# A three-layer field-interaction kernel: one static order across layers and chunks, fewer split tiles, other dense batches

**Profile.** One profiled execution on the slowest core, in us unless ns is written; L12 is line 12 of the kernel. 1 busy time (PEld: TensorE's weight loads), 2 busy tenths in 40 slices (PEclk: granted clock), 3 DMA queues, 4 the chain that ended last, 5 costly groups with the idle time before them and its releaser, 6 DMA issues.

```text
span 1347.8 us, 13078 instructions
## 1 busy us (share of the span) xinstructions
PE 1220.5 (91%) x4272; PEld 794.0 (59%) x4272; DVE 1211.8 (90%) x933; ACT 841.9 (62%) x960; POOL 1031.7 (77%) x519
## 2 busy tenths in 40 slices
PE   0699999999999999999999999999999999999987
PEld 0356656655666666666566666666655656666654
DVE  1699999999999999999999999999999999999980
ACT  1376666667666667766666766666676665677651
POOL 7777877887787788778788778878887878874450
PEclk9899999999999999999999999999999999999996
DMA  6884566654456765445665445566544566554300
GB/s 161 163 153 95 97 122 128 123 108 105 85 99 124 128 126 94 97 92 107 127 127 117 95 88 102 115 129 128 107 95 92 97 124 129 115 106 93 68 1 1
DMA packets 79215, 143.64 MB, mean 107 GB/s; under 512 B 45474, under 2 KB 50842, under 8 KB 74923
## 3 DMA queue, kind: packets, MB, share of 16 engines
q1 hardware_dynamic: 68019, 139.62, 51.4%
q0 software_dynamic: 10240, 2.64, 2.2%
q10 hardware_dynamic: 888, 0.55, 0.3%
HBM read 138.50 MB, written 4.26 MB: 106 GB/s over the span
## 4 chain that ended last, share of the span: by engine, by line
PE 52%; POOL 18%; ACT 12%; DVE 10%; issue 6%; DMA 1%; ACTq 0%; DVEq 0%; POOLq 0%
PE acc L477 18%; POOL zl L318 15%; PE acc L488 10%; PE acc L490 10%; PE acc L489 10%; ACT zh L577 8%; DVE zs L385 7%; ACT hb L580 4%; POOL xg L310 3%; DVE zl L395 2%; DVE zd L390 2%; PE misc L511 1%; PE misc L506 1%; PE misc L505 1%; DMA lx<-x_rows 1%
## 5 line engine op out<-in xcount | busy, mean ns | idle before, releaser
L318 POOL TENSOR_TENSOR zl<-zs,zh 128x1536 fp32r<-128x1536 f32 x192 | 669.4, 3495 | 205.1 <-ACT zh L577 204.1
L488 PE MATMUL acc<-zh,ws 128*128 128x512 f32 (+1 forms) x1024 | 456.6, 446 | 80.2 <-DVE zl L395 72.1
L477 PE MATMUL acc<-zp,wp 128*128 128x512 f32 (+1 forms) x960 | 441.6, 596 | 21.4 <-DVE zp L380 21.4
L310 POOL DMA_INDIRECT xg<-in_table,index x320 | 360.7, 1127 | 75.4 <-issue 67.0
L489 PE MATMUL acc<-zl,ws 128*128 128x512 f32 (+1 forms) x1024 | 405.3, 396 | 0.0
L490 PE MATMUL acc<-zh,ws 128*128 128x512 f32 (+1 forms) x1024 | 405.2, 396 | 0.0
L577 ACT CAST zh<-zd 128x1024 fp32r<-128x1024 f32 (+1 forms) x224 | 227.3, 1015 | 222.5 <-DVE zd L390 221.3
L385 DVE TENSOR_TENSOR zs<-xa,hb 128x1536 f32<-128x1536 f32 x192 | 335.7, 1749 | 7.0 <-ACT hb L580 6.5
L577 ACT CAST zh<-zs 128x1536 fp32r<-128x1536 f32 x192 | 283.5, 1476 | 69.8 <-DVE zs L385 63.3
L580 ACT ACTIVATE hb<-acc,bias 32x512 f32<-32x512 f32 (+1 forms) x384 | 248.4, 647 | 112.9 <-PE acc L490 106.8
L488 PEld LDWEIGHTS acc<-zh,ws 128*128 128x128 f32 (+1 forms) x1024 | 192.9, 188 | 196.6 <-issue 85.5
(11 more groups left out here) (32 smaller groups left out, 173.0 us busy)
## 6 DMA issues: line engine op xcount, KB each, us to landing
xa<-x_rows SPq DMA_DIRECT2D x124, 640.0 KB, 17.1
ly<-x_rows SPq DMA_DIRECT2D x93, 320.0 KB
lx<-x_rows SPq DMA_DIRECT2D x93, 160.0 KB
xg<-in_table,index POOLq DMA_INDIRECT x320, 6.2
x_rows<-xt SPq DMA_DIRECT2D x64, 40.0 KB, 1.7
xa<-x_rows SPq DMA_DIRECT2D x8, 320.0 KB, 7.7
wt<-in_wt SPq DMA_DIRECT2D x2, 512.0 KB, 23.6
zp<-in_w SPq DMA_DIRECT2D x1, 960.0 KB, 6.8
```

The lines of the kernel that those rows point to most:

```text
L310: nc.gpsimd.indirect_dma_start(xg[:, c % K, m, :], None, io["table"], bass.IndirectOffsetOnAxis(index[:, c, m:m + 1].bitcast(U32), 0)).the ...
L318: nc.gpsimd.tensor_tensor(zl[:, slot, 0:op.tiles], zs[:, n % POOL_RING, 0:op.tiles], zh[:, slot, 0:op.tiles].bitcast(F32), ALU.subtract).t ...
L477: last = nc.tensor.matmul(out, wp[layer][:, at + j, :], zp[0:rows, n % PLAIN_RING, j, :], start=(first and j == 0), stop=(final and j == o ...
L488: nc.tensor.matmul(out, low, zhj, start=(first and j == 0), stop=False)
```

**Old kernel.**

| | us |
|---|---|
| profiled execution, own time | 1349.65 |
| its span | 1347.8 |
| TensorE matmul busy | 1220.5 (91%) |
| VectorE busy | 1211.8 (90%) |
| ScalarE busy | 841.9 (62%) |
| GpSimd busy | 1031.7 (77%) |

**Reference program.**

```python
e = jnp.stack([tbl_f[ids[:, f]] for f in range(39)], axis=1)      # (1024, 39, 16), 39 gathers
h = e
for i, S in enumerate([128, 128, 128]):                           # three layers, fp32
    Wr = Ws[i].reshape(39, h.shape[1], S)
    out = relu(einsum('bfd,bgd,fgs->bsd', e, h, Wr) + bs[i][None, :, None])
    h, direct = (out[:, :64], out[:, 64:]) if i < 2 else (None, out)
    outs.append(direct)
z = sum(concatenate(outs, axis=1), axis=-1)                       # (1024, 256)
h = relu(concatenate([z, dense_ctx], 1) @ W_top1 + b_top1)        # 272 -> 512
h = relu(h @ W_top2 + b_top2)                                     # 512 -> 256
y = h @ W_top3                                                    # 256 -> 1
```

**Modification.** Each engine gets one list of (op, chunk ahead) for a step, which runs across the borders of layers and chunks, and a number is kept for each list (`CAST_NO`, `POOL_LOW_NO`, `DVE_LOW_NO`, `HB_NO`). In layer 2 D5 and D6 become plain and F4 shrinks from 3 tiles to 2: split tiles fall from 32 to 28 of 47. The three layers of a chunk share one accumulator. Dense batches have seven chunks (224 columns) and the last four (128 columns); the last batch has a bank for each of its seven pieces, and its first four pieces wait for no copy. The last two pieces of the batch before it follow the last chunk. Two weight stages move from `zp` and `wt12` to the second buffer of `xa`. The loop that ends the diff is ScalarE's order of a step; the lists above it are those of VectorE's products, the casts, the low parts and TensorE.

```diff
-BATCH_CHUNKS = 8
+BATCH_CHUNKS = 7
+BATCH_FIRST = (0, 7, 14, 21, 28, CHUNKS)
...
-F4, P4, D4, D5 = Op("plain", 0, 0, 3), Op("pool", 0, 3, 3), Op("dve", 0, 6, 2), Op("dve", 0, 8, 2)
-P5, P6, D6, F5 = Op("pool", 1, 0, 3), Op("pool", 1, 3, 3), Op("dve", 1, 6, 2), Op("plain", 1, 8, 2)
+F4 = Op("plain", 2, 0, 0, 2)
+P4 = Op("pool", 2, 0, 2, 3)
+D4 = Op("dve", 2, 0, 5, 2)
+D5 = Op("plain", 2, 0, 7, 3)
+P5 = Op("pool", 2, 1, 0, 3)
+P6 = Op("pool", 2, 1, 3, 3)
+D6 = Op("plain", 2, 1, 6, 2)
+F5 = Op("plain", 2, 1, 8, 2)
...
-PRODUCTS = ((D0, FA, FB, FC), (P1, D1, P2, F1, D2, P3, D3, F2), (F4, P4, D4, P5, D5, P6, D6, F5))
-MATMULS = ((FA, FB, FC, D0), (D1, P1, F1, P2, D2, F2, D3, P3), (F4, D4, P4, D5, P5, F5, D6, P6))
+PRODUCTS = ((D2, 0), (F2, 0), (P3, 0), (D3, 0), (FC, 1), (D0, 1), (FA, 1), (FB, 1), (P4, 0), (F4, 0), (D5, 0),
+            (D4, 0), (P5, 0), (F5, 0), (P6, 0), (D6, 0), (D1, 1), (P1, 1), (F1, 1), (P2, 1))
+CASTS = ((P1, 0), (P2, 0), (D2, 0), (P3, 0), (D3, 0), (D0, 1), (P4, 0), (P5, 0), (D4, 0), (P6, 0), (D1, 1))
+POOL_LOWS = ((P6, -1), (P1, 0), (P2, 0), (P3, 0), (P4, 0), (P5, 0))
+DVE_LOWS = ((D2, 0), (D3, 0), (D0, 1), (D4, 0), (D1, 1))
+MATMULS = ((P3, 0), (FC, 1), (FA, 1), (FB, 1), (D0, 1), (D5, 0), (F4, 0), (F5, 0), (P4, 0), (P5, 0), (D4, 0),
+           (D6, 0), (P6, 0), (D1, 1), (F1, 1), (P1, 1), (P2, 1), (D2, 1), (F2, 1), (D3, 1))
+READS = ((3, "straight", 1, 2, 0, "summed"), ("straight", 3, 1, "summed", 0, 2))
...
+        def mlp_bank(m, piece):
+            bank = (*hb, zd[:, 0], zd[:, 1], acc[CHUNKS % ACC_RING], misc)[piece] if m == BATCHES - 1 else misc
+            return bank[:, 0:(BATCH_FIRST[m + 1] - BATCH_FIRST[m]) * B]
...
-            def matmuls(layer, c, op):
-                out = acc[no % ACC_RING][:]
-                if first and no >= ACC_RING:
-                    pe.wait_ge(acc_copied, no - ACC_RING + 1)
+            def matmuls(c, op):
+                out = acc[c % ACC_RING][:]
+                if first and layer > 0:
+                    pe.wait_ge(acc_read[layer - 1], len(READS[layer - 1]) * (c + 1))
+                if first and layer == 0 and c >= ACC_RING:
+                    pe.wait_ge(acc_read[2], c - ACC_RING + 1)
...
+            for c in STEPS:
+                summed0(c)
+                high(c, P1)
+                high(c, P2)
+                high(c, D2)
+                summed2(c - 1)
+                high(c, P3)
+                high(c, D3)
+                high(c + 1, D0)
+                maps_straight(2, c)
+                maps_turned(2, c, 3)
+                maps_turned(2, c, 1)
+                if (c, 1) in MLP_AT:
+                    mlp(*MLP_AT[c, 1])
+                summed1(c)
+                high(c, P4)
+                maps_turned(2, c, 0)
+                maps_turned(2, c, 2)
+                maps_turned(1, c + 1, 3)
+                high(c, P5)
+                high(c, D4)
+                copy_xt(c + 2)
+                maps_straight(1, c + 1)
+                high(c, P6)
+                maps_turned(1, c + 1, 1)
+                maps_turned(1, c + 1, 2)
+                if (c, 3) in MLP_AT:
+                    mlp(*MLP_AT[c, 3])
+                maps_turned(1, c + 1, 0)
+                high(c + 1, D1)
```

More of the change, by code:

```diff
@@ L58, with __init__ @@
-D0 = Op("dve", 0, 0, 2)
-FA, FB, FC = Op("plain", 0, 2, 2), Op("plain", 0, 4, 2), Op("plain", 0, 6, 1)
-L0_UV = {D0: (1, 1), FA: (0, 0), FB: (0, 2), FC: (1, 3)}
-PRODUCTS = ((D0, FA, FB, FC), (P1, D1, P2, F1, D2, P3, D3, F2), (F4, P4, D4, P5, D5, P6, D6, F5))
-MATMULS = ((FA, FB, FC, D0), (D1, P1, F1, P2, D2, F2, D3, P3), (F4, D4, P4, D5, P5, F5, D6, P6))
-SPLITS = [sum(op.tiles for op in ops if op.kind != "plain") for ops in PRODUCTS]
-PLAINS = [sum(op.tiles for op in ops if op.kind == "plain") for ops in PRODUCTS]
+    def __init__(self, kind, layer, half, tile0, tiles):
+        self.kind, self.layer, self.half, self.tile0, self.tiles = kind, layer, half, tile0, tiles
@@ new lines @@
+D0 = Op("dve", 0, 0, 0, 2)
+FA = Op("plain", 0, 0, 2, 1)
+FB = Op("plain", 0, 0, 3, 3)
+FC = Op("plain", 0, 0, 6, 1)
+P1 = Op("pool", 1, 0, 0, 3)
+D1 = Op("dve", 1, 0, 3, 2)
+P2 = Op("pool", 1, 0, 5, 3)
+F1 = Op("plain", 1, 0, 8, 2)
+D2 = Op("dve", 1, 1, 0, 2)
+P3 = Op("pool", 1, 1, 2, 3)
+D3 = Op("dve", 1, 1, 5, 2)
+F2 = Op("plain", 1, 1, 7, 3)
+F4 = Op("plain", 2, 0, 0, 2)
[4 more added lines that the diff above has]
+P6 = Op("pool", 2, 1, 3, 3)
@@ L66 @@
+SPLITS = [sum(op.tiles for op in ops if op.kind != "plain") for ops in LAYER_OPS]
+PLAINS = [sum(op.tiles for op in ops if op.kind == "plain") for ops in LAYER_OPS]
 SPLIT_AT = (0, SPLITS[0], SPLITS[0] + SPLITS[1])
@@ L77, in weight_places, with numbered, in_time @@
     return places
[L80 to L88, removed]
+WEIGHTS_AT = [weight_places(ops) for ops in LAYER_OPS]
+def numbered(order, kinds):
     places = {}
[L91 to L94, removed]
-    return places
+    for step in STEPS:
+        for op, ahead in order:
+            if op.kind in kinds and 0 <= step + ahead < CHUNKS:
+                places[op, step + ahead] = len(places)
+    return places
+def in_time(order, layer):
+    ahead = {op: (-n, place) for place, (op, n) in enumerate(order) if op.layer == layer}
+    return sorted(ahead, key=ahead.get)
 PLAIN_NO = numbered(PRODUCTS, ("plain",))
@@ L101 @@
 DVE_NO = numbered(PRODUCTS, ("dve",))
+CAST_NO = numbered(CASTS, ("pool", "dve"))
+POOL_LOW_NO = numbered(POOL_LOWS, ("pool",))
+DVE_LOW_NO = numbered(DVE_LOWS, ("dve",))
 USED_NO = numbered(MATMULS, ("plain", "pool", "dve"))
 PLAIN_OP = {n: key for key, n in PLAIN_NO.items()}
-SPLIT_OP = {n: key for key, n in SPLIT_NO.items()}
+POOL_OP = {n: key for key, n in POOL_NO.items()}
+DVE_OP = {n: key for key, n in DVE_NO.items()}
+CAST_OP = {n: key for key, n in CAST_NO.items()}
 PLAIN_RING, POOL_RING, SPLIT_RING, ACC_RING, HB_RING = 3, 2, 4, 2, 3
-def hb_no(layer, c, half):
-    return 2 * HALVES * c + HALVES * (layer - 1) + half
+PLAIN_TILES = max(op.tiles for op, _ in PRODUCTS if op.kind == "plain")
+MATMULS_OF = [in_time(MATMULS, layer) for layer in range(3)]
+HB_NO = {}
+for _step in STEPS:
+    for _layer, _half, _ahead in MAPS:
+        if 0 <= _step + _ahead < CHUNKS:
+            HB_NO[_layer, _step + _ahead, _half] = len(HB_NO)
+HB_MAPS = {n: key for key, n in HB_NO.items()}
 def build(nc, io):
@@ L243, in _, with products_done @@
         def _(sp):
[L244 to L248, removed]
+            def products_done(layer, c):
+                for op in LAYER_OPS[layer]:
+                    if op.kind == "plain":
+                        sp.wait_ge(plain_ready, PLAIN_NO[op, c] + 1)
+                    else:
+                        sp.wait_ge(split_product, SPLIT_NO[op, c] + 1)
             def load_l0(c):
@@ L304, in gather @@
             def gather(c, some):
-                if c >= CHUNKS:
+                if c not in range(CHUNKS):
                     return
@@ L313, in gather, with low @@
                     ).then_inc(gathered[c % K], 16)
[L315 to L318, removed]
+            def low(c, op):
+                if c not in range(CHUNKS):
+                    return
+                slot = CAST_NO[op, c] % SPLIT_RING
+                pool.wait_ge(high_ready, CAST_NO[op, c] + 1)
+                nc.gpsimd.tensor_tensor(zl[:, slot, 0:op.tiles], zs[:, POOL_NO[op, c] % POOL_RING, 0:op.tiles],
                                         zh[:, slot, 0:op.tiles].bitcast(F32), ALU.subtract).then_inc(pool_low, 1)
@@ L331, in _ @@
                 gather(c, range(GATHERS))
[L332 to L343, removed]
+            for c in STEPS:
+                low(c - 1, P6)
+                low(c, P1)
+                low(c, P2)
+                if c >= 0:
+                    gather(c + 3, range(0, 1))
+                low(c, P3)
+                if c >= 0:
+                    gather(c + 3, range(1, 9))
+                low(c, P4)
+                if c >= 0:
+                    gather(c + 3, range(9, 10))
+                low(c, P5)
         @block.vector
@@ L358, in _, with operands, product @@
                                         flat(ws[rows, 0, tiles]).bitcast(F32), ALU.subtract).then_inc(w_low, 1)
-            def operands(layer, c, op):
-                if layer == 0:
+            def operands(c, op):
+                if op.layer == 0:
                     u, v = L0_UV[op]
                     return lx[:, u:u + 1, :].to_broadcast([ROWS0, op.tiles, N]), ly[:, v:v + op.tiles, :]
-                maps = hb[hb_no(layer, c, op.half) % HB_RING]
+                maps = hb[HB_NO[op.layer, c, op.half] % HB_RING]
                 return xa[:, c % 2, op.tile0:op.tile0 + op.tiles, :], maps[:].unsqueeze(1).to_broadcast([P, op.tiles, N])
-            def product(layer, c, op):
-                rows = rows_of(layer)
-                if layer > 0:
+            def product(c, op):
+                if c not in range(CHUNKS):
+                    return
+                rows = rows_of(op.layer)
```

(138 more changed lines are left out.)

281 lines of the change are left out of this document (117 added, 164 removed).

**Forecast.** The prediction took VectorE to bound the kernel before, TensorE close behind, and TensorE to bound it after. From 1348.3 us it took 35 us in the middle and 12 us at the end: 1301 us, range 1276 to 1325 us.

**Outcome.** The edit saved 5.2% of the run time.

The changed kernel took 1278.03 us (1277.81 to 1278.98), beside 1349.01 us for the kernel before on the same chip: a ratio of 0.9476 (95% interval 0.9459 to 0.9492), 71 us less. The forecast of 1301 us lay 23 us too high, and the time fell near the low end of its range (1276 to 1325 us).

A forecast was written before the change was run, and what follows sets the result against it.

The forecast's parts named there:

- VectorE bounds the kernel before: Middle stretch: VectorE busy 37.6 us of a 39.6 us chunk, about 35.2 us after dropping two low parts.
- ScalarE loses two casts: Each chunk in the middle: ScalarE does two casts less, while GpSimd's six subtractions stay; no time was given for it.
- The new orders fill TensorE's idle time: Middle: new orders put layer 0 and plain tiles where TensorE waits, removing most of its 2.1 us idle a chunk.
- A step of 38.5 us: Middle: TensorE, at 38.1 us or less with plain tiles, becomes the bound; step about 38.5 us, saving 35 us.
- 12 us at the end: From last layer-2 matmul to copy of y, 27 us: half-wide matmuls and a bank per piece take 12 us off.
- The feared wait on the shared accumulator: Layer 2's first matmul waits for six reads of layer 1's: 3.7 us a step, kernel about 1385 us; slower chance 0.09.

**Why the prediction was right, and where its reasons were wrong.**

**The main cause.** Four tiles of layer 2 made plain, with everything else as it was, took the kernel from 1350 to 1295.67 us: 54 of the 71 us. They did it by shortening a loop of waits whose length was the step: a cast and a low part left it, and TensorE's part lost a tile. In the kernel before, one turn of the chain that ended last reads (start, duration, what):

```profile
892.09 0.50 PE acc L488
...
901.92 4.29 PE acc L477 x10
...
915.42 0.23 PE misc L462 x2
...
915.73 0.04 ACT xt L566
...
916.00 0.77 ACT zh L577
...
917.50 0.64 ACT hb L580
...
918.16 1.02 ACT zh L577
...
919.21 0.06 DVE zl L395
...
920.35 1.76 DVE zs L385
...
922.18 1.49 ACT zh L577
...
923.75 3.49 POOL zl L318
...
927.38 0.95 POOL xg L310
928.35 3.51 POOL zl L318
...
931.90 0.50 PE acc L488
```

It comes back to the same matmul after 931.90 - 892.09 = 39.8 us. TensorE's part ends with the transposes at 915.65; the other 16.3 us go through ScalarE (copy, cast of P6, maps, cast of D6), VectorE (D6's low part, which ends at 920.35, then the next chunk's first product), ScalarE again and two subtractions of GpSimd. Between 918.16 and 920.35 stand the cast and the low part of D6, 2.2 us, which a plain D6 doesn't have; F4 with two tiles instead of three takes another 0.86 us out of TensorE's part. An estimate from these rows is 39.8 - 2.2 - 0.9 = 36.7 us. It is too low: in the chain of the run told next, ScalarE's other maps and the copy for a sum stand in D6's place ahead of the next cast. With the plain tiles and two dummy copies on ScalarE in each chunk, one of them inside the loop, the chain measured 38.7 us from that matmul back to itself, so some 37.7 us without the copy.

That is just below what TensorE has to do in a step with a dense piece (37.8 us), and 21 of the 32 steps have one. So TensorE becomes the bound there: the step measured 37.79 us with the plain tiles alone, TensorE busy for 596.65 us of 600. In the steps without a piece (37.7 us) it still waits for a low part (TensorE's timeline of that run: start, duration, instruction, idle before):

```profile
231.85 0.50 PE L486 MATMUL acc<-zh,ws 128*128 128x512 f32 x1 [1.32 <-DVE zl L395]
```

That a loop and not an amount of work set the step is also shown in the kernel before itself: with nothing changed but its transposes, three split tiles earlier on TensorE, it took 1335.56 us, 12 us less. What each of the four tiles brought was not tried one by one.

**"VectorE bounds the kernel before": wrong, and the step that failed.** The forecast read it from 37.6 us of work in a step of 39.6 us. Two subtractions of 1.18 us, put back on VectorE in each chunk where the low parts had stood, brought it to 591.50 us busy of 600 and cost 2.8 us (1298.46 against 1295.67 us). What a low part was worth came from its place: D6's stands in the loop above, D5's does not. The Trainium skill, "Perfetto Trace Analysis", section "Identifying the Most-Contended Engine", says that the engine with the highest occupancy is to be optimized first, and judges TensorE by other measures than its busy time. By it VectorE, 95% busy in the middle, comes first; here the measurement differs, for work put back on VectorE to 99% busy cost next to nothing.

**"ScalarE loses two casts", told in passing: half a cause, by its place.** Two copies of 1 us on ScalarE, put where the casts of D5 and D6 had stood, cost 22.7 us (1318.35 us); ahead of layer 0's cast, where ScalarE waits some 4 us anyway, they cost nothing (1294.89 us). Even of the first two only the one in D6's place stands in the loop; the other fills ScalarE's wait for the transposes.

**"The new orders fill TensorE's idle time": true in the result, small in the sum.** With the plain tiles there and the old batches kept, the new orders took the kernel from 1295.67 to 1290.04 us. A step without a dense piece fell from 37.72 to 36.95 us; one with a dense piece stayed (37.81 and 37.82 us), since there TensorE's own work leaves nothing to gain. With 32 split tiles, in the arrangement that I tried, the new orders made a longer loop, 41.15 us, and a slower kernel, 1392.11 us; another arrangement was not tried.

**A step of 38.5 us: mis-sized, 37.4 us measured.** The forecast took TensorE's work from its busy time (37.5 us) and added 0.65 us for the plain tiles. The prices of the tiles were right (0.70 and 0.86 us), but the busy time before held ends of matmuls that run on into waits (a matmul recorded at 0.39 us starts 0.23 us after the one ahead). By starts the tiles cost 32 x 0.70 + 15 x 0.86 = 35.3 us before and 28 x 0.70 + 19 x 0.86 = 35.9 us after; the transposes add 0.2 us. A step of the changed kernel measured 37.6 us with a dense piece and 37.0 us without one, and 0.6 us of the latter is a wait, told below. The middle gave 29 x 2.2 = 63 us where 35 us were forecast. The end went the other way: behind the last copy of the transposed rows the kernel gained 7.5 us (114.9 to 107.4 us), not 12, for the new orders lengthen the last chunk by some 4 us (with the old batches 113.5 us lie behind that copy in the old orders and 117.7 us in the new ones). That the time still fell into the range owes something to luck: the forecast was 28 us short in the middle and 4.5 us too generous at the end.

**12 us at the end: right, for more reasons than were given.** Putting the old dense batches back cost 12.0 us (1290.04 against 1278.03 us). From layer 2's last matmul to the copy of y the chain takes 11 us in place of 27 us, half the width explaining only a part. The end of that run and of the changed kernel, by stretch:

```profile
1258.60:1288.20 29.60, 21.50 (x44) 11.85 (x44) 1.92 (x2) 3.88 (x8) 0.00 (x0) 0.60 0.00 1
```

```profile
1264.50:1277.20 12.70, 9.30 (x57) 6.78 (x55) 1.95 (x2) 3.93 (x10) 0.00 (x0) 1.00 0.00 0
```

With the old batches TensorE waits for the last sums and for the copy of each piece, and the granted clock (third number from the end) is 0.60 in the mean, most of the stretch at the lower of its levels, 1.2 of 2.4 GHz; eight passes of 256 columns take 3.80 us. With the new ones TensorE goes on almost without a pause, the clock stays at 1.00, and eight passes of 128 columns take 1.16 us, less than a third. The two chains (start, duration, what):

```profile
1276.27 3.80 PE misc L588 x8
```

```profile
1272.15 1.16 PE zd L592 x8
```

From the 17 us some 6 are given back: layer 2's last matmul comes at 1264.5 us instead of 1258.6 us, where dense pieces of the batch before now run in the last steps. Which share is the clock's and which the banks' was not tried.

**The feared wait on the shared accumulator: it came, but small.** The forecast's way to a slower kernel was 3.7 us of wait in each step for the reads of the accumulator that three layers now share. TensorE's waits for these reads sum to 9.6 us in the whole changed kernel: 5.0 us in the last chunk, and some 0.6 us in each of eight early steps, which have no dense piece (TensorE's timeline of one of them: start, duration, instruction, idle before):

```profile
227.55 2.84 PE L557 MATMUL acc<-zp,wp 128*128 128x512 f32 x6 [0.58 <-ACT hb L674]
```

**What to carry to other kernels.**

When two engines are each 95% busy and the step is longer than the work of either, follow the chain of waits until it comes back to the same instruction: if that distance is the step, what counts is the time inside that loop, and work outside of it is free as long as its engine has idle time left: 2.4 us a chunk on VectorE cost 2.8 us in all, 5.7 us cost 106 us. A dummy instruction of the right length, moved from one place of an engine's list to another, prices the place; it needs a look at its own duration in the trace before it is believed. The last batch of a pipelined kernel is worth cutting small and giving banks of its own, since TensorE then hardly waited here and kept its clock (1.00 against 0.60).

**What the runs showed of the hardware that was not expected.**

In these runs a subtraction or product of VectorE whose two operands both lie in SBUF was held up by a running subtraction of GpSimd until that ended, and the wait shows as a longer instruction, not as idle time. GpSimd and VectorE in the run whose added subtractions had both operands in SBUF (start, duration, instruction):

```profile
909.27 3.51 POOL L320 TENSOR_TENSOR zl<-zs,zh 128x1536 fp32r<-128x1536 f32 x1
...
914.68 3.49 POOL L320 TENSOR_TENSOR zl<-zs,zh 128x1536 fp32r<-128x1536 f32 x1
```

```profile
911.35 2.48 DVE L403 TENSOR_TENSOR waste<-ws 128x992 f32<-128x992 f32 x1
...
916.01 3.22 DVE L403 TENSOR_TENSOR waste<-ws 128x992 f32<-128x992 f32 x1
```

GpSimd ends at 912.78 and 918.17, VectorE at 913.83 and 919.23: 1.05 and 1.06 us later, however long ago it had begun. With one operand in PSUM the same subtraction took 1.18 us. The first product of layer 0 (from `lx` and `ly`, both in SBUF) shows the same: D0, 1024 columns, took 2.25 us in the kernel before and ended 1.1 us after GpSimd; FC, 512 columns and first now, took some 1.47 us, where a free one takes 0.68 us, and ended 0.56 us after GpSimd. The time left after GpSimd's end goes with the columns. The Trainium skill, "SBUF — State Buffer", section "Who interferes with whom", says that a VectorE instruction with two SBUF inputs contends with a GpSimd instruction that reads SBUF; by that rule, the trace agrees.
